# A graph-network kernel: loops of the six edge passes written out, tile numbers loaded group by group, and expert rows scattered and gathered in place

## The diff under test

In all six edge passes the loops of ScalarE, TensorE and VectorE are written out, so that addresses and semaphore values are constants. VectorE's load of tile numbers moves from once per ten groups to once per group, with two values or one. (SyncE's loop in the filter stays.) send_tokens scatters straight from the row tile and the index tile, without the two copies; take_results gathers by the slot tile itself, with a ring of ten buffers in place of five and no index copies. Both are written out.

```diff
@@ edge_pass (edge_filter alike)
-            with act.Fori(0, n_loop - 1) as it:
+            for it in range(n_loop):
                 for j in range(U):
                     body(it, j)
-            for j in range(U):
-                body(n_loop - 1, j)
...
-            with pe.Fori(0, n_loop - 1) as it:
+            for it in range(n_loop):
...
-            def unit_tiles(g):
-
-                if softmax is not None:
-                    return tile_ids(nc, mybir.EngineType.DVE, tile_of, g)
-                tiles = tile_ids(nc, mybir.EngineType.DVE, tile_of, g * G, U * G)
-                return [tiles[n * G:(n + 1) * G] for n in range(U)]
-
-            with dve.Fori(0, n_loop - 1) as it:
-                tiles = unit_tiles(it * U)
+            for it in range(n_loop):
                 for j in range(U):
-                    body(it, j, tiles[j])
-            tiles = unit_tiles((n_loop - 1) * U)
-            for j in range(U):
-                body(n_loop - 1, j, tiles[j])
+                    tiles = tile_ids(nc, mybir.EngineType.DVE, tile_of, (it * U + j) * each, each)
+                    body(it, j, tiles if shared else tiles[0])
@@ send_tokens
-            with pool.Fori(0, NTG) as it:
-                for u in range(TG):
-                    pool.wait_ge(copied, 1 + it * (2 * TG) + 2 * u + 2)
+            pool.wait_ge(order, 1 + 4)
+            for t in range(NT):
+                u = t % TG
+                if t >= TG:
+                    pool.wait_ge(sent[u], 32 * (t // TG))
                     pool.nop(nofuse=True)
-                    for i in range(2):
-                        pool.indirect_dma_start(
-                            out=rows, out_offset=bass.IndirectOffsetOnAxis(ap=idx[:, u, i:i + 1], axis=0),
-                            in_=out[:, u, :], in_offset=None).then_inc(sent[u], 16)
+                for i in range(2):
+                    pool.indirect_dma_start(
+                        out=rows, out_offset=bass.IndirectOffsetOnAxis(ap=to[:, i, t:t + 1], axis=0),
+                        in_=XR[:, t, :], in_offset=None).then_inc(sent[u], 16)
@@ take_results
-        Y = st.sb("Y", [P, TG, 2, D])
+        Y = st.sb("Y", [P, U, 2, D])
...
-            with pool.Fori(0, NTG) as it:
-                for u in range(TG):
-                    pool.wait_ge(noted, 1 + it * TG + u + 1)
-                    pool.wait_ge(kept, 1 + it * TG)
+            for t in range(NT):
+                u = t % U
+                if t >= U:
+                    pool.wait_ge(kept, 1 + t - U + 1)
                     pool.nop(nofuse=True)
...
-            note(0)
-            with dve.Fori(0, NTG - 1) as it:
-                add(it)
-                note(it + 1)
-            add(NTG - 1)
+            for t in range(NT):
+                u = t % U
+                x = k.X[:, t, :]
+                for i, sem in ((0, first), (1, kept)):
...
+                    dve.scalar_tensor_tensor(out=x, in0=Y[:, u, i, :], scalar=weight[:, i, t:t + 1], in1=x,
+                                             op0=ALU.mult, op1=ALU.add).then_inc(sem, 1)
```

More of the change, by code:

```diff
@@ L1721, in send_tokens @@
     with stage(nc, tag) as st:
-        out = st.sb("out", [P, TG, D])
         no_slot = st.sb("no_slot", [P, 2, NT])
@@ L1725, in send_tokens @@
         to = st.sb("to", [P, 2, NT], I32)
-        idx = st.sb("idx", [P, TG, 2], I32)
         spare_i = st.sb("spare_i", [P, 1], I32)
         spare = st.sb("spare", [P, 1])
-        order, copied, spare_made = st.sem("order"), st.sem("copied"), st.sem("spare_made")
+        order, spare_made = st.sem("order"), st.sem("spare_made")
         sent = [st.gather_sem(f"sent{u}") for u in range(TG)]
@@ L1742, in _ @@
             dve.wait_ge(order, 1 + 4)
-            def copy(it):
-                for u in range(TG):
[L1746 to L1755, removed]
         @block.gpsimd
@@ L1993, in take_results @@
     with stage(nc, tag) as st:
-        idx = st.sb("idx", [P, TG, 2], I32)
-        Y = st.sb("Y", [P, TG, 2, D])
-        noted, first, kept = st.sem("noted"), st.sem("first"), st.sem("kept")
-        fetched = [[st.gather_sem(f"fetched{u}_{i}") for i in range(2)] for u in range(TG)]
+        Y = st.sb("Y", [P, U, 2, D])
+        first, kept = st.sem("first"), st.sem("kept")
+        fetched = [[st.gather_sem(f"fetched{u}_{i}") for i in range(2)] for u in range(U)]
         block = st.block()
@@ L2001, in _ @@
         def _(pool):
-            with pool.Fori(0, NTG) as it:
-                for u in range(TG):
-                    pool.wait_ge(noted, 1 + it * TG + u + 1)
-                    pool.wait_ge(kept, 1 + it * TG)
+            for t in range(NT):
+                u = t % U
+                if t >= U:
+                    pool.wait_ge(kept, 1 + t - U + 1)
                     pool.nop(nofuse=True)
[L2007 to L2010, removed]
+                for i in range(2):
+                    pool.indirect_dma_start(out=Y[:, u, i, :], out_offset=None, in_=results,
+                                            in_offset=bass.IndirectOffsetOnAxis(ap=slot[:, i, t:t + 1], axis=0))\
+                        .then_inc(fetched[u][i], 16)
@@ L2012, in _ @@
         @block.vector
         def _(dve):
[L2014 to L2028, removed]
@@ L2030, in _ @@
-            note(0)
-            with dve.Fori(0, NTG - 1) as it:
-                add(it)
-                note(it + 1)
-            add(NTG - 1)
+            for t in range(NT):
+                u = t % U
+                x = k.X[:, t, :]
+                for i, sem in ((0, first), (1, kept)):
+                    dve.wait_ge(fetched[u][i], (t // U + 1) * 16)
+                    if i == 1:
+                        dve.wait_ge(first, 1 + t + 1)
+                    dve.scalar_tensor_tensor(out=x, in0=Y[:, u, i, :], scalar=weight[:, i, t:t + 1], in1=x,
+                                             op0=ALU.mult, op1=ALU.add).then_inc(sem, 1)
@@ L2380, in _ @@
                 body(0, j, None)
-            with dve.Fori(0, n_loop - 1) as it:
-                tiles = tile_ids(nc, mybir.EngineType.DVE, tile_of, it * (U * G), U * G)
+            for it in range(n_loop):
                 for j in range(U):
[L2384 to L2387, removed]
+                    body(it, j, tile_ids(nc, mybir.EngineType.DVE, tile_of, (it * U + j) * G, G))
             for v in range(U):
```

## What the kernel has to compute

```python
x = x + _L0_gnn_ref(_layernorm(x), edge_index, L0_gnn_W, L0_gnn_a)          # edge pass e0
x = x + _L0_ffn_ref(...)
x = x + _L1_gnn_ref(_layernorm(x), edge_index, L1_gnn_W, ...)               # edge pass e2
x = x + _L1_ffn_ref(...)                                                    # top 2 of 8 experts: send_tokens, take_results
x = x + _L2_gnn_ref(_layernorm(x), L2_gnn_W, ..., src, dst)                 # edge passes e40, e41
x = x + _L2_ffn_ref(...)
x = x + _L3_gnn_ref(_layernorm(x), edge_attr_64, src, dst, ...)             # edge_filter e6
x = x + _L3_ffn_ref(...)                                                    # edge pass e7, then experts

def _gat_conv(h, W_l, al, ar, b, src, dst, n):
    hp = h @ W_l
    e = leaky_relu((hp @ al)[src] + (hp @ ar)[dst])
    ex = exp(e - segment_max(e, dst)[dst])
    alpha = ex / segment_sum(ex, dst)[dst]
    return segment_sum(hp[src] * alpha[:, None], dst) + b
```

## Baseline

| | |
|---|---|
| median of 3 runs | 7178.65 us (7175.38 to 7180.57) |
| the profiled execution | 7164.1 us, span 7162.3 us |
| PE / PEld busy | 5072.6 (71%) / 3885.9 (54%) |
| DVE busy | 3919.2 us (55%) |
| ACT busy | 2626.4 us (37%) |
| POOL busy | 3496.5 us (49%) |
| instructions | 105608 |

### Its profile

One profiled execution on the slowest core, in us unless ns is written; L12 is line 12 of the kernel. 1 busy time (PEld: TensorE's weight loads), 2 busy tenths in 40 slices (PEclk: granted clock), 3 DMA queues, 4 the chain that ended last, 5 costly groups with the idle time before them and its releaser, 6 DMA issues. The chain is left out here.

```text
span 7162.3 us, 105608 instructions
## 1 busy us (share of the span) xinstructions
PE 5072.6 (71%) x22029; PEld 3885.9 (54%) x22029; DVE 3919.2 (55%) x14764; ACT 2626.4 (37%) x7924; POOL 3496.5 (49%) x3634
## 2 busy tenths in 40 slices
PE   0112997499788618984888688629599887777698
PEld 0001776366566417763666566517266555666576
DVE  6611666433466641115888688761377644888622
ACT  0001555322344402213777577501411152444321
POOL 3676776577277427604776477400077601444100
PEclk9955777799778659996999799759799995555599
DMA  4113333000133325542444233300144500000000
GB/s 187 33 42 48 103 100 78 15 10 10 55 104 104 69 84 178 177 148 83 104 103 87 83 102 102 60 22 2 30 130 130 118 6 6 6 6 6 17 12 18
DMA packets 399966, 497.86 MB, mean 70 GB/s; under 512 B 213760, under 2 KB 308155, under 8 KB 398620
## 3 DMA queue, kind: packets, MB, share of 16 engines
q0 software_dynamic: 150976, 312.71, 18.3%
q1 hardware_dynamic: 240156, 168.36, 8.1%
q10 hardware_dynamic: 8640, 14.97, 0.6%
HBM read 423.65 MB, written 72.12 MB: 69 GB/s over the span
## 5 line engine op out<-in xcount | busy, mean ns | idle before, releaser
L852 PE MATMUL e_psO<-e_ROWS,e_S 128*128 128x257 f32 (+3 forms) x4080 | 1336.9, 458 | 67.9 <-DVE e_ROWS L936 62.2
L755 POOL DMA_INDIRECT e_ROWS<-table,src_other x840 | 826.0, 983 | 418.9 <-issue 221.9
L755 POOL DMA_INDIRECT e_ROWS<-table,dst_other x880 | 842.3, 957 | 296.0 <-issue 241.5
L852 PEld LDWEIGHTS e_psO<-e_ROWS,e_S 128*128 128x128 f32 x4080 | 870.1, 247 | 155.7 <-issue 60.5
L2283 POOL DMA_INDIRECT e_ROWS<-table,src_other x420 | 401.7, 956 | 619.6 <-POOLq L80 491.9
L765 ACT ACTIVATE e_ST<-e_psS 128x256 f32<-128x256 f32 x1020 | 389.7, 382 | 768.7 <-PE e_psS L883 764.7
L883 PE MATMUL e_psS<-ident,e_S 128*128 128x128 f32 x2040 | 509.0, 340 | 167.0 <-DVE e_S L1028 159.9
L807 ACT ACTIVATE e_VAL<-e_S,e_FAR 128x128 f32<-128x128 f32 x1520 | 508.0, 391 | 219.2 <-DVE e_FAR L1013 218.7
L867 PEld LDWEIGHTS e_psZ<-e_NB,e_ST 128*128 128x128 f32 x2400 | 405.4, 240 | 292.2 <-issue 291.7
L1549 PE MATMUL m_psA<-XT,m_W 128*128 x1440 | 408.6, 441 | 195.7 <-DMA m_W<-in_fw 132.8
L867 PE MATMUL e_psZ<-e_NB,e_ST 128*128 (+2 forms) x2400 | 443.3, 291 | 142.9 <-DVE e_NB L1000 125.4
(11 more groups left out here) (463 smaller groups left out, 10052.2 us busy)
## 6 DMA issues: line engine op xcount, KB each, us to landing
m_W<-in_mW SPq DMA_DIRECT2D x64, 1024.0 KB, 5.7
e_ROWS<-table,src_other POOLq DMA_INDIRECT x1260
e_ROWS<-table,dst_other POOLq DMA_INDIRECT x880
src_table<-os_fill ACTq DMA_DIRECT2D x20, 693.0 KB
e_FE<-src_table SPq DMA_DIRECT2D x210, 64.0 KB, 2.1
src_rec<-in_attr SPq DMA_DIRECT2D x3, 3234.0 KB
rows<-pt_zeros SPq DMA_DIRECT2D x4, 2048.0 KB, 13.0
m_XR<-rows SPq DMA_DIRECT2D x32, 256.0 KB
```

What stands on the lines that cost most here:

```text
L755: pool.indirect_dma_start(out=ROWS[:, v, i, :], out_offset=None, in_=table, in_offset=bass.IndirectOffsetOnAxis(ap=other[:, c:c + 1], axis ...
L852: ins = pe.matmul(psO[:, v % 2, i % each, 0:tw], S[:, v, i, :], ROWS[:, v, i, :], start=(shared or i == 0), stop=(shared or i == G - 1))
```

## Timing with the edit

Faster: a run takes 1.7% less time than it did.

The kernel takes 7056.09 us (median of 4 runs, 7050.76 to 7064.59) against 7179.61 us: ratio 0.9828, 95% interval 0.9811 to 0.9845, so 1.7% faster. The forecast was 2% slower.

A forecast was written before the change was run, and what follows sets the result against it. The prediction took VectorE to limit e7 and, with the loads, e40 and e41; +35 (e7), +132 (e40, e41), +10 (e0, e2, e6), -14 and -10 us summed to +153 us, 7330 us, with 8 chances in 10 for 7120 to 7480 us.

The forecast's parts named there:

- the price of a load in every group: VectorE, every group: a one-value load exposes an estimated 0.65 us; in e7 160 loads add 104 us.
- What it carried over to e40 and e41: VectorE in e40 and e41 goes to 2.89 us a group, above the gathers' 2.59: +132 us over 440 groups.
- e2: An edge pass where VectorE has more slack; with e0 and e6 expected at 0 to +30 us, taken as +10.
- e6: An edge pass where VectorE has more slack; with e0 and e2 expected at 0 to +30 us, taken as +10.
- Register arithmetic: Whole kernel: constant addresses free the sequencer of register arithmetic, perhaps -10 us.
- The body tops of e7: VectorE's loop in e7: removing 16 body tops of 4.3 us each saves 69 us.
- The scatter and gather: take_results loses four refills of 3.55 us, -14 us; the scatter, limited by GpSimd's issue, stays.
- The way named for a faster result: VectorE's sequencer runs ahead and hides the short loads: -69 - 14 us, about 7095 us; faster by over 0.2% had 0.17.
- e0: An edge pass where VectorE has more slack; with e2 and e6 expected at 0 to +30 us, taken as +10.

## Afterwards

### Why the prediction was wrong

**The main cause.** The gain lies in e7, the pass that VectorE limits: it went from 673.3 to 591.5 us, 82 of the 123 us by which the median fell, and with VectorE's loop written out in e7 alone the kernel already took 7094.72 us (ratio 0.9883). Two things that the written-out loop removes pay for most of it, and the runs separate them.

- The jump back was dear because of where the loop's body of 283 instructions lay. With e7's code unchanged but its loop 20 instructions higher or 100 lower in VectorE's stream, e7 took 628.0 and 626.6 us; put back to its old place it took 677.3 us. The idle time at the 16 body tops was 72.2, 33.1, 33.2 and 72.1 us for the old place, the two others and the old place again, and the instruction queue moved 167, 97, 98 and 167 packets. So at the old place the turns of the loop fetched their instructions anew, and this was 45 us of e7. The Trainium skill, "Runtime: NRT & Kernel Launch", section "Instruction fetch mechanics", says that the sequencer holds two blocks of 256 instructions for most engines and that a jump out of them waits for a fetch. By an estimate from the block size of that page, a body of 283 lies in two blocks, or in three where it starts in the last 26 places of one. The trace agrees in that the jump back waited at one place and not at the two others; where the blocks begin no run shows.
- The sequencer worked out addresses and semaphore values that constants made needless. Leave out the gaps at the loads: e7 then takes (628.0 - 33.1)/160 = 3.72 us a group with the loop at a good place, and (570.8 - 25.3)/160 = 3.41 us written out with one load per ten groups, 0.31 us a group or 49 us in e7. That this is register arithmetic is read from the timeline, which has the difference at the instructions with a computed address or semaphore value: 0.22 and 0.15 us from one to the next before, 0.13 and 0.08 us after, where FUSED_REGOPS of 57 ns stood.

The body tops at a good place, 33 us with their loads of ten values, went too, and the 160 loads of one value cost 46 us in their place: 45.3 + 49.4 + 33.1 - 46.0 = 81.8 us.

**The step that failed first: the price of a load in every group.** The prediction took 0.68 us, SyncE's load of three values, for a load of one on VectorE and set 0.65 us of idle time for each. The load of one value took 0.30 us, that of two 0.53 us. One load of one value cost e7 0.29 us: the next instruction started 0.37 us after the last with the load between them, and 0.08 us without. In e7 that is 46 us, where 104 us were set. That the load holds VectorE up was right: with each load padded to ten values, 1.07 or 2.28 us long, the kernel took 7964.4 us and the gaps, 0.97 and 2.18 us, were nearly as long as the loads. With 0.29 us the same sum would have been -23 us in e7 and nothing in e40 and e41, -37 us in all or some 7140 us, so this step alone turned the sign. Most of the rest of the way to 7056 us is in the steps below.

**What it carried over to e40 and e41.** VectorE was to need 2.89 us a group, over the gathers' 2.59 us, for +132 us. It needs 2.38 us with the load, and the passes took 579.9 and 578.1 us, where they took 580.6 and 586.6 us: nothing, or a few microseconds less. As in e2 and e6, GpSimd's gathers set the pace and hide what VectorE gains and loses.

**Register arithmetic** was put at -10 us for the whole kernel, without a row behind it. It is -49 us in e7 alone, for there VectorE is the limit. The prediction did not compare the distances between neighbouring instructions with and without computed values; the trace of before had them.

**The body tops of e7** were put at -69 us. Their idle time was 72.2 us, so the size was right, but it was read as a property of a loop. More than half of it, 39 us, was that of a loop at an unlucky place: moving the loop by 20 or by 100 instructions brought as much without writing anything out.

**The scatter and gather** were put at -14 us, and the stretch with them became 13.8 us shorter in the whole change and 12.5 us alone. Alone they nonetheless made the kernel some 60 us faster (7122.51 us, ratio 0.9913), through the moved loop of e7. This is why the parts do not add up: e7's loop alone (-1.2%) and the scatter and gather alone (-0.9%) would give 2.1%, the whole gives 1.7%, since both hold the same 45 us, and the whole has besides it what the other loops bring.

**The way named for a faster result** was that the sequencer runs ahead and hides the loads, for 7095 us. The direction came true but not the reason: the loads are not hidden, as the padded ones show.

**What stays open.** With all of VectorE's loops written out, and nothing else, the kernel took 7060.49 us, 34 us less than with that of e7 alone. In the profiled executions 20 us of it lie in e0. In those with VectorE's loop written out there e0 took 562.8 to 567.8 us, at granted clocks of 0.77 to 0.84 of full speed; in the six with the loop it took 571.0 to 586 us, at 0.71 to 0.74. Some 15 us are likely gained, but how much is the loop and how much the clock was not separated. The stretch ahead of e6, unchanged, took 17.5 us more in the profiled execution after; it took 580 to 594 us in the kernel before and in the experiments, so no cause is given for it.

The best form that was run is the written-out loops with one load for ten groups: 7029.04 us (ratio 0.9790), since loading in every group costs e7 21 us.

### What to carry to other kernels

Before pricing a loop's overhead, find the engine that limits the pass: the same written-out loops were worth 82 us in e7 and next to nothing where GpSimd's gathers set the pace. A body of 283 instructions paid 2.5 to 3 us a turn here, or nothing, by its place alone. So when a stage with unchanged code changes its time, look at the idle time at the loop's top and at the packets of the instruction queue before crediting the edit; a few fillers ahead of the loop tell. Price a register load from one on the same engine with the same number of values. Measure it from start to start of the instructions around it, as the idle time of 0.21 us was less than the 0.29 us that it cost. Keep loads together: one of ten values took 1.06 or 2.3 us, ten of one cost 2.9 us.

### What was not expected of the hardware

Loads of ten values took 1.06 or 2.3 us, and which one depended on where the first value lay. In the loop, where a load began at value 0, 10, 20, ..., every second was short; in the padded kernel, where it began one value further each time, every fourth was. The values are 4 bytes wide, so the short ones fit a start on a multiple of 16 bytes. The loads of 20 values, whose starts are all multiples of 20, took 1.35 us, less than a long one of ten. That the 16 bytes are the reason was read from this pattern and not tried by moving the tile.
